# One core: GpSimd order, place of z, bf16 one-hot rows and gates on ScalarE in a fused attention and routing kernel

**Profile.** One profiled execution on the slowest core, in us unless ns is written; L12 is line 12 of the kernel. 1 busy time (PEld: TensorE's weight loads), 2 busy tenths in 40 slices (PEclk: granted clock), 3 DMA queues, 4 the chain that ended last, 5 costly groups with the idle time before them and its releaser, 6 DMA issues.

```text
span 607.9 us, 15587 instructions
## 1 busy us (share of the span) xinstructions
PE 491.3 (81%) x4316; PEld 397.1 (65%) x4316; DVE 447.2 (74%) x2510; ACT 347.7 (57%) x974; POOL 376.0 (62%) x450
## 2 busy tenths in 40 slices
PE   0637997979989989989989989973499999999910
PEld 0324765757667666667667767652399999999910
DVE  5365686879999999899899899976355666656625
ACT  1426555646566557556556655542188888888810
POOL 6125375667877878878878788866155546554520
PEclk9998997989999999999999999995599999999975
DMA  8689999998899889789779775001222222222249
GB/s 207 180 195 211 210 292 247 278 237 180 208 228 205 192 215 218 184 216 228 177 202 233 175 216 115 16 20 38 75 57 72 69 68 70 67 69 72 59 127 287
DMA packets 151069, 97.51 MB, mean 160 GB/s; under 512 B 13002, under 2 KB 143512, under 8 KB 150984
## 3 DMA queue, kind: packets, MB, share of 16 engines
q1 hardware_dynamic: 146136, 87.45, 60.1%
q0 software_dynamic: 4416, 8.87, 4.6%
q10 hardware_dynamic: 432, 0.21, 0.1%
HBM read 68.34 MB, written 28.68 MB: 160 GB/s over the span
## 4 chain that ended last, share of the span: by engine, by line
PE 33%; DVE 19%; DMA 10%; SPq 9%; issue 8%; POOL 6%; ACT 5%; DVEq 1%; POOLq 0%; ACTq 0%
PE s_ps L1427 6%; PE m L1440 5%; DMA y_scr<-y_g,dest_i 5%; DVE score L902 4%; PE t_ps L1282 4%; PE c_ps L1292 3%; SPq L419 2%; PE m L1360 2%; POOL score L523 2%; PE m L1405 2%; DMA k_st<-part_scr 2%; DMA part_scr<-qk_p 2%; SPq L371 2%; POOL y_scr L612 2%; DVE hot_b L1039 2%
## 5 line engine op out<-in xcount | busy, mean ns | idle before, releaser
L902 DVE CUSTOM_DVE_ANT_0 score<-s_ps,score 128x128 f32<-128x128 f32 x512 | 132.4, 279 | 43.6 <-PE s_ps L1272 43.3
L523 POOL TENSOR_TENSOR score<-score,top 128x512 f32<-128x512 f32 x128 | 132.5, 1036 | 14.6 <-DVE top L902 14.0
L612 POOL DMA_INDIRECT y_scr<-y_g,dest_i x72 | 78.0, 1084 | 75.9 <-ACT y_g L786 57.0
L661 ACT ACTIVATE prob<-t_ps 128x512 f32<-128x512 f32 x128 | 75.7, 591 | 26.1 <-PE t_ps L1282 25.9
L1282 PE MATMUL t_ps<-ident_r,score 128*128 128x128 f32 x512 | 83.6, 286 | 2.0 <-DVE gamma L876 2.0
L1427 PE MATMUL s_ps<-h_mt,score 128*128 128x128 f32 x576 | 78.8, 281 | 3.7 <-ACT h_mt L772 3.7
L778 ACT ACTIVATE hid<-s_ps,score 128x128 f32<-128x128 f32 x288 | 81.6, 373 | 0.2 <-PE s_ps L1427 0.2
L1189 DVE COPY score<-w_e 128x1156 f32 x72 | 55.8, 775 | 31.9 <-issue 31.6
L1440 PE MATMUL m<-score,hid 128*128 128x128 f32 x576 | 77.1, 278 | 0.3 <-ACT hid L778 0.3
L1427 PEld LDWEIGHTS s_ps<-h_mt,score 128*128 128x128 f32 x576 | 71.7, 196 | 5.7 <-ACT h_mt L772 5.7
L540 POOL DMA_INDIRECT rows_scr<-row,slot_i x64 | 64.0, 1000 | 16.6 <-issue 15.6
(11 more groups left out here) (193 smaller groups left out, 1056.3 us busy)
## 6 DMA issues: line engine op xcount, KB each, us to landing
score<-in_bias_dram SPq DMA_DIRECT2D x64, 512.0 KB, 8.7
part_scr<-qk_p SPq DMA_DIRECT2D x64, 192.0 KB
q_st<-part_scr SPq DMA_DIRECT2D x16, 512.0 KB
k_st<-part_scr SPq DMA_DIRECT2D x32, 256.0 KB
rows_in<-rows_scr SPq DMA_DIRECT2D x72, 69.0 KB, 1.8
part_scr<-qk_p SPq DMA_DIRECT2D x32, 128.0 KB
w_e<-in_exp_w_dram SPq DMA_DIRECT2D x16, 256.0 KB, 4.3
score<-y_scr SPq DMA_DIRECT2D x6, 512.0 KB, 7.0
```

What stands on the lines that cost most here:

```text
L523: nc.gpsimd.tensor_tensor(sl, sl, top[:, n.ring(2), 4 * c:4 * c + 4].unsqueeze(2).broadcast_to((P, 4, P)), ALU.subtract).then_inc(g_sub, 1)
L612: nc.gpsimd.indirect_dma_start(y_scr[:, :], bass.IndirectOffsetOnAxis(ap=dest_i[:, n.ring(4):n.ring(4) + 1], axis=0), y_g[:, n.ring(4)], N ...
L661: nc.scalar.activation(prob[:, c % 2], t_ps[c % 2][:, :], ACT.Exp).then_inc(a_exp, 1)
L902: ins = nc.vector.tensor_tensor_reduce(score[:, n.ring(4), h, :], s_ps[c % 2][:, k * P:(k + 1) * P], score[:, n.ring(4), h, :], 1.0, -3.4e ...
```

**Old kernel.**

| what | before |
| --- | --- |
| median of 3 runs (lowest to highest) | 610.01 us (606.78 to 612.29) |
| the profiled execution's own time | 609.87 us |
| its span | 607.9 us |
| PE, DVE, ACT, POOL busy, share of the span | 81%, 74%, 57%, 62% |
| stretch 100 to 340 us: PE, DVE busy | 217.78 and 213.87 of 240 us |
| the same stretch: ACT, POOL busy | 142.58 and 184.84 us |
| the same stretch: granted PE clock, DMA share | 0.98, 0.89 |
| stretch 60 to 100 us: DMA share | 1.02 |

**Reference program.**

```python
x = _ln(src) * (1.0 + scale) + shift                      # src: 32 batches of 128 tokens x 128
q, k, v = (heads(x @ W + b) for W, b in ...)              # 16 heads of 8
scores = where(mask, -inf, q @ k.T / sqrt(8) + attention_bias)
x = x + softmax(scores) @ v @ Wo + bo
x = x + _gelu2((_ln(x) * g2 + beta2) @ W1 + b1) @ W2 + b2
...
h = (x - mu) * rsqrt(var + 1e-05) * ln_g + ln_b           # second layer, on the x above
h = (h - m_t) * rsqrt(v_t + 1e-08) * gamma + beta         # m_t, v_t: over the 128 tokens
probs = softmax(h_flat @ router_w)                        # 8 experts
gates, idx = top_k(probs, 2); gates = gates / gates.sum(-1)
y = sum over the two experts of gate * (relu(h @ exp_w1 + exp_b1) @ exp_w2 + exp_b2)
return x + y
```

**Patch.** POOL does the subtraction of group 1 right after that of group 0, ahead of the power that makes the feed-forward norm's factor (`rs_2`). DVE makes `z_3` between the second and third head of group 1, no longer after that group. The two one-hot rows `hot` are bf16 and are both given to PE, whose matmuls add them in PSUM (four small matmuls for two), and DVE's sum `hot_b` is gone. The two gates of a token are computed by ACT, after its tanh in the slot of s-6, and not by DVE in the slot after.

```diff
@@ -257,8 +258,7 @@
         top8 = sb("top8", [P, 8])
         ix8 = sb("ix8", [P, 8], U32)
         gate = sb("gate", [P, 4])
-        hot = sb("hot", [P, 2, TOPK, E])
-        hot_b = sb("hot_b", [P, E], BF16)
+        hot = sb("hot", [P, 2, TOPK, E], BF16)
         count = sb("count", [P, E])
         pick = sb("pick", [P, TOPK, E])
         slot_i = sb("slot_i", [P, 4, TOPK], I32)
@@ -533,7 +533,7 @@
             def scatter(n):
 
                 pool.wait_ge(a_dest, n.v + 1)
-                pool.wait_ge(v_gates, 2 * n.v + 2)
+                pool.wait_ge(a_gates, 2 * n.v + 2)
                 pool.wait_ge(v_pos, 2 * n.v + 2)
                 settle(pool, n)
                 for k in range(TOPK):
@@ -562,13 +562,12 @@
                     scatter(s.batch(7))
                 if s.batch(0):
                     sub(s.batch(0), 0)
+                    sub(s.batch(0), 1)
                 n = s.batch(2)
                 if n:
                     pool.wait_ge(v_x2, 4 * n.v + 4)
                     nc.gpsimd.tensor_tensor(rs_2[:, n.ring(2):n.ring(2) + 1], mv_2[:, n.ring(2), 1:2], m_half[:, 0:1],
                                             ALU.pow).then_inc(g_r2, 1)
-                if s.batch(0):
-                    sub(s.batch(0), 1)
                 n = s.batch(4)
                 if n:
                     pool.wait_ge(v_statt, 3 * n.v + 3)
@@ -732,8 +732,14 @@
                 n = s.batch(6)
                 if n:
                     act.wait_ge(v_route, 3 * n.v + 2)
-                    wait(act, v_gates, 2 * n.v)
+                    wait(act, a_gates, 2 * n.v)
                     nc.scalar.activation(gate[:, 1:2], gate[:, 0:1], ACT.Tanh, scale=0.5).then_inc(a_gate, 1)
+                    act.wait_ge(a_gate, n.v + 1)
+                    if n.v == 0:
+                        act.wait_ge(const_ready, CONSTS)
+                    for k in range(TOPK):
+                        nc.scalar.activation(row[:, n.ring(4), k, GATE:GATE + 1], gate[:, 1:2], ACT.Identity,
+                                             bias=p_half[:, 0:1], scale=k - 0.5).then_inc(a_gates, 1)
                 if p:
                     exps(p, 2)
                 n = s.batch(4)
@@ -971,14 +977,6 @@
 
                 return (put_rows,)
 
-            def gates(n):
-
-                dve.wait_ge(a_gate, n.v + 1)
-                wait(dve, g_rows[n.ring(4)], 32 * n.turn(4))
-                for k in range(TOPK):
-                    nc.vector.tensor_scalar(row[:, n.ring(4), k, GATE:GATE + 1], gate[:, 1:2], k - 0.5, 0.5,
-                                            ALU.mult, ALU.add).then_inc(v_gates, 1)
-
             def slot(s):
 
                 n = s.batch(3)
@@ -1011,6 +1006,14 @@
                     wait(dve, p_ct, n.v)
                     nc.vector.tensor_tensor(ctx_n[:].rearrange("p (h d) -> p h d", d=HD), c9[:, :, 0:HD],
                                             r_den[:].unsqueeze(2).broadcast_to((P, H, HD)), ALU.mult).then_inc(v_ctx, 1)
+                z = s.batch(4)
+
+                def norm_z():
+                    dve.wait_ge(g_r3, z.v + 1)
+                    wait(dve, p_zt, z.v)
+                    nc.vector.tensor_scalar(z_3[:], res(z), mv_3[:, z.ring(2), 0:1],
+                                            rs_3[:, z.ring(2):z.ring(2) + 1], ALU.subtract, ALU.mult).then_inc(v_z, 1)
+
                 n = s.batch(6)
                 if n:
 
@@ -1028,20 +1031,15 @@
                                                 ALU.subtract).then_inc(v_route, 2)
 
                     def one_hot(n=n):
-                        dve.wait_ge(v_rt, 3 * n.v + 2)
+                        dve.wait_ge(v_rt, 2 * n.v + 2)
+                        wait(dve, p_pos, n.v - 1)
                         nc.vector.tensor_tensor(hot[:, n.ring(2)], ix8[:, 0:TOPK].unsqueeze(2).broadcast_to((P, TOPK, E)),
                                                 iota_e[:].unsqueeze(1).broadcast_to((P, TOPK, E)),
-                                                ALU.is_equal).then_inc(v_rt, 1)
-
-                    def both_hot(n=n):
-                        dve.wait_ge(v_rt, 3 * n.v + 3)
-                        wait(dve, p_pos, n.v)
-                        nc.vector.tensor_tensor(hot_b[:], hot[:, n.ring(2), 0], hot[:, n.ring(2), 1],
-                                                ALU.add).then_inc(v_route, 1)
-
-                    scores(s.batch(0), 1, find, one_hot, both_hot)
+                                                ALU.is_equal).then_inc(v_route, 1)
+
+                    scores(s.batch(0), 1, find, norm_z if z else None, one_hot)
                 else:
-                    scores(s.batch(0), 1)
+                    scores(s.batch(0), 1, None, norm_z if z else None)
                 if not s.odd and s.pair(4):
 
                     j = s.pair(4)
@@ -1073,13 +1071,6 @@
                     dve.wait_ge(v_hf3, n.v + 1)
                     nc.vector.scalar_tensor_tensor(coef[:, 2:3], mv_t[:, r, 0:1], coef[:, 1:2], b_n,
                                                    ALU.mult, ALU.add).then_inc(v_hf, 1)
-
-                n = s.batch(4)
-                if n:
-                    dve.wait_ge(g_r3, n.v + 1)
-                    wait(dve, p_zt, n.v)
-                    nc.vector.tensor_scalar(z_3[:], res(n), mv_3[:, n.ring(2), 0:1],
-                                            rs_3[:, n.ring(2):n.ring(2) + 1], ALU.subtract, ALU.mult).then_inc(v_z, 1)
                 scores(s.batch(0), 2)
                 n = s.batch(3)
                 if n:
@@ -1379,8 +1369,9 @@
 
                     d = s.batch(6)
                     pe.wait_ge(v_route, 3 * d.v + 3)
-                    mm(m1[:, 3 * P:3 * P + E], before[:], hot_b[:], start=True, stop=True)
-                    ins = mm(m1[:, 3 * P + E:3 * P + 2 * E], ones_b[:], hot_b[:], start=True, stop=True)
+                    for lhs, at in ((before, 3 * P), (ones_b, 3 * P + E)):
+                        for k in range(TOPK):
+                            ins = mm(m1[:, at:at + E], lhs[:], hot[:, d.ring(2), k], start=(k == 0), stop=(k == TOPK - 1))
                     ins.then_inc(p_pos, 1)
                 if s.batch(2):
                     d = s.batch(2)
```

More of the change, by code:

```diff
@@ L176, in build @@
         m_half = sb("m_half", [P, 4])
+        p_half = sb("p_half", [P, 1])
         iota_e = sb("iota_e", [P, E])
@@ L304, in build @@
         g_part, a_dest = sem("g_part"), sem("a_dest")
-        v_gates = sem("v_gates")
+        a_gates = sem("a_gates")
         v_mv, v_posc, v_hf3, v_rt = sem("v_mv"), sem("v_posc"), sem("v_hf3"), sem("v_rt")
@@ L314, in build @@
         B1_STEPS = 14
-        CONSTS = 20
+        CONSTS = 21
         PADS_POOL, PADS_SP = 2, 5
@@ L595, in _ @@
             step(nc.gpsimd.memset(v_pad[:, :, :, HD:HD + 1], 1.0), 20)
+            step(nc.gpsimd.memset(p_half[:], 0.5), 21)
             all_slots(pool, slot)
@@ L1000, in slot @@
                 scores(s.batch(0), 0, *both(chain, places(s.batch(7)) if s.batch(7) else ()))
-                if s.batch(7):
-                    gates(s.batch(7))
                 n = s.batch(2)
@@ L1022, in find @@
                     def find(n=n, lg=lg):
-                        dve.wait_ge(v_rt, 3 * n.v + 1)
+                        dve.wait_ge(v_rt, 2 * n.v + 1)
                         settle(dve, n)
@@ L1137, in last_places @@
                     step()
-                gates(n)
             def tile_rounding():
```

**Estimate beforehand.** PE and DVE were taken to bound the first stage together, 91% and 89% busy. Odd slots gaining about 0.5 us and even ones 0.1, so 0.3 us by 32 batches, about 10 us, gave 600 us (590 to 610, 8 in 10).

**Outcome.** The edit cost 3.2% of the run time.

The changed kernel takes 630.91 us (625.19 to 632.4, 4 runs) against 611.15 us (606.78 to 613.94, 4 runs) for the kernel before: a ratio of 1.0322, with a 95% interval of 1.0272 to 1.0372. It is slower by about 20 us, where 600 us was forecast. The profiled execution took 632.4 us, with a span of 630.7 us.

The account below looks back on a forecast made before the run.

Parts of the forecast that it names:

- ACT gets about 0.4 us, which stands on the chain in even slots.: First stage, ACT: the two moved gates add about 0.4 us a slot, in even slots just ahead of the exponential.
- the sum: The forecast's total: odd slots gain about 0.5 us, even ones 0.1, so 0.3 us by 32 batches, about 10 us.
- DVE sheds about 0.5 us a slot: DVE loses the one-hot sum, 0.54 us, and two gates, about 0.2 us; z's wait for POOL takes 0.2 us.
- PE no longer waits for z, 0.36 us a slot.: PE's wait for z, 7.6 us in 21 batches, goes; two tiny matmuls add about 0.1 us.
- The order on GpSimd counts as nothing.: Earlier subtraction on POOL fills a 39.5 us wait and frees n_2, but x_n may wait instead; counted as nothing.
- The way to the other side: Slower case: ACT's 0.4 us on every slot's path, x_n and subtraction stalling up to 0.7 us; 617 us, chance 0.1.

**Why the prediction was wrong.**

The forecast was 600 us, from 0.5 us gained in each odd slot and 0.1 us in each even one. The kernel takes 630.91 us for 611.15, 1.0322 of before. The main cause is the place of the two gates on ACT, directly ahead of the third exponential of the slot: with the gates alone put back on DVE the kernel took 614.51 us (1.007 of before, 1.0034 to 1.0106), 16.4 us less, and with the same two operations left on ACT but moved to the end of its slot, 612.76 us (1.0074 of before). The other 4 us are the order on GpSimd. Two steps of the prediction failed: the price of the gates on ACT was too small, and the time taken off DVE, counted as a gain, brought none.

- **"ACT gets about 0.4 us, which stands on the chain in even slots."** The mechanism was right, also in that it was even slots alone: with the gates on ACT they last 11.45 us for 10.94, and odd slots 11.76 us either way. The size was too small: one gate takes 0.29 us where the tanh's 0.18 us was used for it, and from tanh to exponential it is 0.70 us for 0.18. That is 0.5 us by 16 even slots, 8 us, and the sum had it almost paid for by DVE's gain.
- **What the sum left out.** The other 8 us or so of the gates come by two ways that weren't in it. The first are stalls: coef, a DVE operation of one or two columns on which the exponential depends by way of the second norm, stands 1.7 to 2.7 us beside the end of GpSimd's scatter and the subtractions behind it. The changed kernel has three such slots (15.4, 15.2 and 14.7 us for about 11.4); with the gates alone put back one is left, with the order alone put back two, with the gates at the end of the slot, or with the order alone done, one as well, and before, as with both put back, there is none. So the gates are not their only cause, but two of the three went with them, 3.4 us each. The second is the granted clock, which fell to 0.50, the 1.2 GHz level, for some 3 us at a time: its mean over 140 to 340 us was 0.97 in the changed kernel and with the order alone put back, and 1.00 before and in the four kernels without gates ahead of the exponential. Three such falls without a stall cost 2.4 us.
- **"DVE sheds about 0.5 us a slot", of which odd slots were to keep all.** This step failed. With z's place and the one-hot rows as the only parts left, the kernel took 609.19 us for 608.46 (1.0045), no gain. Ahead of coef, at which DVE hands over to ACT, z pays the same waits for GpSimd as the sum that was removed: 0.73 and 0.94 us for z and the rows, where the rows and their sum had taken 0.68 and 0.98 us, and coef starts 5.05 us into the even slot in both. Behind coef z's 0.43 us did go, and that didn't shorten the slot either. I subtracted busy time from DVE as a whole and didn't ask on which side of coef it lay, nor whether PE would then wait for something else. No run removed the sum and left z where it was, so it is not shown that less work ahead of coef would have brought anything. The gates' 0.2 us on DVE were worth nothing that shows: with them on DVE the kernel took 1.007 of before, with them at the end of ACT's slot 1.0074.
- **"PE no longer waits for z, 0.36 us a slot."** The wait for z went, 7.6 us in 240 us, but with z's place and the one-hot rows alone PE's wait for the exponential rose from 1.5 to 6.2 us and a wait of 3.2 us for another DVE result came in. So it wasn't a gain. With the whole change the wait for the exponential is 18.8 us, of which the gates' share is the part above 6.3 us, what it is with them on DVE.
- **"The order on GpSimd counts as nothing."** It costs about 4 us: done alone, it made 615.16 us of 610.81 (1.0084). In each odd slot the two x_n, the norms of a pair of batches, go from 0.60 to 1.45 us and n_2 from 0.93 to 0.34 us, 0.26 us a pair. Both moves were named, their difference was not worked out. GpSimd's wait for the norm's statistics, which the earlier subtraction was to fill, went only from 39.5 to 34.1 us.
- **The way to the other side.** The prediction named a slower outcome, 617 us, by these two mechanisms: the gates on ACT's path and x_n against the subtraction. It was the right one to name and deserved more than a chance of 0.1. It too was 14 us short, for want of the stalls and the clock, and it had the gates in every slot, where they cost in even ones alone.

What stays open: why the clock falls at 232, 280 and 328 us in the changed kernel. A wait of PE of 1.1 us ends within 1 us before each fall, but five equal ones in the same 200 us aren't followed by one, and with the gates at the end of ACT's slot PE stands nine times for 1.1 us at another point and the clock stays at 1.00. That it goes with the gates' place is shown, how it comes about is not. Nor was it tried what sets off the first of the long stalls. In each of them a coef operation begins about 0.4 us into GpSimd's second scatter; in most other slots coef meets the first scatter and takes its 0.14 us. What makes it late was not tested.

**What to carry to other kernels.**

Before work is moved to an engine because it is little loaded (ACT is busy 57%), look at what stands behind the new place in that engine's queue and who waits for it: 0.5 us ahead of an exponential cost 16 us here, and the same two operations nothing that shows at the end of the slot. Busy time taken off an engine is a gain only if a hand-over that others wait for then comes earlier: measure the time from a fixed mark in each slot to that hand-over, before and after, and ask what the next engine will wait for instead. And where PE is 91% busy, a small delay can be paid a second time, in rare long slots and through its clock.

**What the runs showed of the hardware.**

- A DVE norm from SBUF to SBUF that met a GpSimd subtraction ended within 0.1 us of it: n_2 0.93 us beside a subtraction and 0.35 without, two x_n 1.45 and 0.60 us. The scores, which read PSUM too, stay at 0.25 to 0.29 us beside the same subtractions. The Trainium skill, "SBUF — State Buffer", section "Who interferes with whom", says that a DVE instruction with two SBUF inputs contends with a GpSimd instruction that reads SBUF, and that one in a two-port mode and a GpSimd instruction block each other fully, whoever issues first going ahead. These rows agree with that.
- The block can outlast the GpSimd operation that it began beside: coef, two columns wide and 0.14 us long as a rule, took 2.61 us, through the rest of a scatter and two whole subtractions of 2.05 us together. With one subtraction behind the scatter, an operation of one column took 1.67 us. The same section lets whoever issues first have the ports; here the DVE operation had started before both subtractions by the profile and still came last, so the measurement goes further than the page.
- An ACT operation of one column took 0.19 us as a tanh with a constant scale and 0.29 us as an identity with its bias from SBUF. The Trainium skill, "ScalarE: Activation LUTs", section "What ACT_TABLE_LOAD costs", gives 186 ns with immediate scale and bias and about 280 ns with a per-partition bias, beside the length; the trace agrees (186 and 287 ns).
- The granted clock fell to 0.50 for about 3 us within 0.2 us of the end of a PE wait of 1.14 us (from 230.60 us), and did not behind one of 1.13 us at 207.38 us in the same kernel, nor behind an idle time of 1.82 us in the kernel with only the order changed.
